# A graph network on one core: in-degrees by searching the sorted list, three pick and window buffers, and an earlier copy of edge features

## What was changed

The in-degrees no longer come from the histogram, which keeps only the source half. In the opening the first destination of each tile of 125 edges is counted by node, summed to the last tile that begins at or before each node, and that tile is gathered (98 indirect DMAs more, three gathers before each copy from block 48 on) and compared with the node. `WSLOTS = 3` buffers replace two for `win` and `pick`. ScalarE copies the edge features of chunk c + 1 before it waits for `run` of chunk c, and copies `prod` before tanh. VectorE makes the low one-hot tile right behind the sum for tanh, the high one where both were.

```diff
+KSLOTS, WSLOTS = 4, 3
 # opening, GpSimd: between the blocks
+for b in range(12 * SLOTS, NB):
+    for u in range((b - 12 * SLOTS) * 3, min((b - 12 * SLOTS + 1) * 3, UC + NB)):
+        if u < UC:
+            pool.indirect_dma_start(out=kk[:, u, :], ...)
+            continue
+        v = u - UC
+        q = v // SEARCH
...
+        pool.indirect_dma_start(
+            out=found_dst[:, q % 2, v % SEARCH, :], out_offset=None, in_=dst_tiles,
+            in_offset=bass.IndirectOffsetOnAxis(ap=last_i[:, v:v + 1], axis=0)).then_inc(dst_in[q % 2], 16)
+    duplicate(b, b % SLOTS, b // SLOTS)
 # opening, VectorE: 7 times
+def search(q):
+    at = slice(q * SEARCH, (q + 1) * SEARCH)
+    dve.wait_ge(iota_done, 6)
+    dve.wait_ge(dst_in[q % 2], 16 * SEARCH * (q // 2 + 1))
+    link.then(nc.vector.tensor_tensor(upto_node[:, :, :], found_dst[:, q % 2, :, :],
+                                      node_no[:, at].unsqueeze(2).to_broadcast([P, SEARCH, MT]), ALU.is_le))
+    nc.vector.tensor_reduce(in_tile[:, at], upto_node[:, :, :], AX.X, ALU.add).then_inc(searched, 1)
 # chunks
-lo = sb(c2, "lo", [P, 2 * G, P], BF16)
-hi = sb(c2, "hi", [P, 2 * G, NB], BF16)
+lo = sb(c2, "lo", [P, G, P], BF16)
+hi = sb(c2, "hi", [P, G, NB], BF16)
-win = sb(c2, "win", [P, 2, K, D])
+win = sb(c2, "win", [P, WSLOTS, K, D])
-pick = sb(c2, "pick", [P, 2, K * MT])
+pick = sb(c2, "pick", [P, WSLOTS, K * MT])
 # VectorE, picks
-if j >= 2 or later(c):
-    dve.wait_ge(found_mm, b - 1)
+if j >= WSLOTS or later(c):
+    dve.wait_ge(found_mm, b - WSLOTS + 1)
 # TensorE, histogram
 for g in range(G):
-    for e in range(2):
-        last = nc.tensor.matmul(hist[:, e * NB:(e + 1) * NB], lo[:, 2 * g + e, :], hi[:, 2 * g + e, :],
-                                start=False, stop=False)
+    last = nc.tensor.matmul(hist, lo[:, g, :], hi[:, g, :], start=False, stop=False)
 # ScalarE
+def take_ef(c, s, i, t0=0, t1=G):
+    act.wait_ge(ef_in[s], 16 * (i + 1))
+    act.wait_ge(prod_done, c + (1 if t0 else 0))
+    nc.scalar.copy(arg_ps[:, t0:t1, :], ef[:, s, t0:t1, :]).then_inc(ef_taken, 1)
...
-else:
-    act.wait_ge(ef_in[s], 16 * (i + 1))
-    act.wait_ge(prod_done, k)
-    nc.scalar.copy(arg_t, ef[:, s, t0:t1, :]).then_inc(ef_taken, 1)
-act.wait_ge(tanh_arg, k + 1)
-nc.scalar.activation(arg_t, arg_t, ACT.Tanh).then_inc(tanh_done, 1)
...
 nc.scalar.copy(prod[:, t0:t1, :], gs[:, s, t0:t1, D:2 * D]).then_inc(spare_ready, 1)
+act.wait_ge(tanh_arg, k + 1)
+nc.scalar.activation(arg_t, arg_t, ACT.Tanh).then_inc(tanh_done, 1)
...
+if follows:
+    take_ef(*follows)
 act.wait_ge(run_ready, k + 1)
```

More of the change, by code:

```diff
@@ L43 @@
 UC = -(-(BLOCKS * K + 1) // P)
-KSLOTS = 4
+KSLOTS, WSLOTS = 4, 3
 MADE = "made by the program itself, in these bounds"
 assert T * P == E and NB * P >= N and G * CHUNKS == T and GB * GROUPS == NB and GROUPS % 2 == 0
-assert KEYS == P and BLOCKS * K >= STEPS and FAR % 5 == 0 and FAR % 2 == 1 and PER % 2 == 0
+assert KEYS == P and BLOCKS * K >= STEPS and FAR % 5 == 0 and FAR % 2 == 1 and PER % 2 == 0 and PER % WSLOTS == 0
 def later(count):
@@ L599, in gnn_program @@
         tail = sb(ctx, "tail", [P, RW])
+        ends = sb(ctx, "ends", [P, 1 + NB])
         pe_tab = sb(ctx, "pe_tab", [1, BLOCKS * 16], U8)
@@ L657, in gnn_program @@
             LP, LB = BLOCKS // 5, 5
+            TILE_OF = T // MT
+            SEARCH = 14
             NK = TPP * MT
             blank = sb(c1, "blank", [P, BLANK])
-            key_a = sb(c1, "key_a", [P, NK], I32)
-            key_b = sb(c1, "key_b", [P, NK], I32)
+            key_ab = sb(c1, "key_ab", [P, 2 * NK], I32)
+            key_a, key_b = key_ab[:, 0:NK], key_ab[:, NK:2 * NK]
             key_c = sb(c1, "key_c", [P, NK], I32)
@@ L683, in gnn_program @@
             sp_rows = sb(c1, "sp_rows", [LP, LB, 2], I32)
+            first_low = sb(c1, "first_low", [P, TILE_OF], I32)
+            first_high = sb(c1, "first_high", [P, TILE_OF], I32)
+            node_low = kk[:, :, :].rearrange("p u e -> p (u e)")[:, 0:TILE_OF * P // 2].bitcast(BF16).rearrange("p (k j) -> p k j", j=P)
+            node_high = sb(c1, "node_high", [P, TILE_OF, NB], BF16)
+            ps_n = ps(c1, "ps_n", [P, 3, NB])
+            node_marks = sb(c1, "node_marks", [P, NB])
+            all_n = sb(c1, "all_n", [P, NB])
+            node_cum = sb(c1, "node_cum", [P, NB])
+            last_tile = sb(c1, "last_tile", [P, NB])
+            last_i = sb(c1, "last_i", [P, NB], I32)
+            node_no = sb(c1, "node_no", [P, NB], I32)
+            assert SEARCH * MT <= NK
+            found_dst = key_ab[:, 0:2 * SEARCH * MT].rearrange("p (k b e) -> p k b e", k=2, e=MT)
+            upto_node = key_c[:, 0:SEARCH * MT].bitcast(F32).rearrange("p (b e) -> p b e", e=MT)
+            in_tile = sb(c1, "in_tile", [P, NB])
+            last_ready = sem(c1, "last_ready")
+            dst_in = [sem(c1, f"dst_in{k}") for k in range(2)]
+            searched = sem(c1, "searched")
+            dst_tiles = dst.rearrange("(t e) -> t e", e=MT)
             blank_ready, keys_ready, keys_out = sem(c1, "blank_ready"), sem(c1, "keys_ready"), sem(c1, "keys_out")
@@ L797, in _ @@
                               allow_small_or_imprecise_dtypes=True).then_inc(iota_done, 1)
+                    pool.iota(node_no[:, :], [[P, NB]], base=0, channel_multiplier=1,
+                              allow_small_or_imprecise_dtypes=True).then_inc(iota_done, 1)
                     part(pool, duplicate, 1, 12)
@@ L801, in _ @@
                     pool.sem_inc(pool_past, 1)
-                    for n in range(12, 20):
-                        for u in range((n - 12) * 5, min((n - 11) * 5, UC)):
-                            pool.indirect_dma_start(
[L805 to L809, removed]
+                    pool.wait_ge(marks_mm, 2)
+                    pool.sem_inc(pool_past, 1)
+                    for b in range(12 * SLOTS, NB):
+                        for u in range((b - 12 * SLOTS) * 3, min((b - 12 * SLOTS + 1) * 3, UC + NB)):
+                            if u < UC:
+                                pool.indirect_dma_start(
+                                    out=kk[:, u, :], out_offset=None, in_=tile_keys,
+                                    in_offset=bass.IndirectOffsetOnAxis(ap=cum_i[:, u:u + 1], axis=0)).then_inc(kk_in, 16)
+                                continue
+                            v = u - UC
+                            q = v // SEARCH
+                            if v == 0:
+                                pool.wait_ge(last_ready, 1)
+                                pool.sem_inc(pool_past, 1)
+                            if q >= 2 and v % SEARCH == 0:
+                                pool.wait_ge(searched, q - 1)
+                                pool.sem_inc(pool_past, 1)
+                            pool.indirect_dma_start(
+                                out=found_dst[:, q % 2, v % SEARCH, :], out_offset=None, in_=dst_tiles,
+                                in_offset=bass.IndirectOffsetOnAxis(ap=last_i[:, v:v + 1], axis=0)).then_inc(dst_in[q % 2], 16)
+                        duplicate(b, b % SLOTS, b // SLOTS)
                     pool.wait_ge(idx_in, 64)
@@ L851, in _ @@
                     nc.tensor.matmul(ps_m[:, 2, :], ones[:, :], marks[:, :], start=True, stop=True).then_inc(cum_mm, 1)
-                    part(pe, project, 9, END)
+                    pe.wait_ge(hots_ready, 2)
+                    for k in range(TILE_OF):
+                        last = nc.tensor.matmul(ps_n[:, 0, :], node_low[:, k, :], node_high[:, k, :], start=k == 0, stop=k == TILE_OF - 1)
+                    last.then_inc(marks_mm, 1)
+                    part(pe, project, 9, 11)
+                    pe.wait_ge(marks_ready, 2)
+                    nc.tensor.matmul(ps_n[:, 1, :], upto[:, :], node_marks[:, :], start=True, stop=True)
+                    nc.tensor.matmul(ps_n[:, 2, :], ones[:, :], node_marks[:, :], start=True, stop=True).then_inc(cum_mm, 1)
+                    part(pe, project, 11, END)
                     closing(project)
@@ L907, in _ @@
                                             u_high[:, :].unsqueeze(2).to_broadcast([P, TPP, UC]), ALU.is_equal).then_inc(hots_ready, 1)
-                    part(dve, quarters, 4, 8)
+                    part(dve, quarters, 4, 6)
+                    firsts = dst_sb[:, 1:1 + T].rearrange("p (k e) -> p k e", e=MT)[:, :, 0]
+                    nc.vector.tensor_scalar(first_low[:, :], firsts, P - 1, None, ALU.bitwise_and)
+                    link.then(nc.vector.tensor_scalar(first_high[:, :], firsts, 7, None, ALU.logical_shift_right))
+                    nc.vector.tensor_tensor(node_low[:, :, :], iota_row[:, 0:P].unsqueeze(1).to_broadcast([P, TILE_OF, P]),
+                                            first_low[:, :].unsqueeze(2).to_broadcast([P, TILE_OF, P]), ALU.is_equal)
+                    nc.vector.tensor_tensor(node_high[:, :, :], iota_row[:, 0:NB].unsqueeze(1).to_broadcast([P, TILE_OF, NB]),
```

(97 more changed lines are left out.)

21 lines of the change are left out of this document (10 added, 11 removed).

## The program it belongs to

```python
# x [12500, 64]; src, dst, etype [400000], dst sorted; efeat [400000, 64]; 32 relations
h_proj = einsum('nd,rde->rne', h, relation_weight)
t_r, h_r = h_proj[etype, src], h_proj[etype, dst]
att = sum(t_r * tanh(h_r + efeat), axis=-1)
a = softmax of att over the edges of one dst
h_nb = segment_sum(h[src] * a[:, None], dst)
out = leaky_relu((h + h_nb) @ res_w1.T) + leaky_relu(h * h_nb @ res_w2.T)
x = layernorm(x + out)
# second layer: mean over in-edges, sources weighted by 1 / out-degree
rst = segment_sum((x / clip(out_degree, 1))[src], dst) / clip(in_degree, 1)
x = layernorm(x + rst)
```

## The kernel as it stood

| stretch (us) | PE busy | DVE busy | ACT busy | POOL busy | DMA share | GB/s |
|---|---|---|---|---|---|---|
| 0 to 500 (opening) | 268.85 | 207.77 | 163.63 | 155.84 | 0.93 | 347 |
| 2000 to 4000 (far) | 1405.66 | 1217.97 | 383.08 | 1391.34 | 0.60 | 165 |
| 5500 to 7000 (near) | 156.28 | 1185.30 | 349.02 | 912.32 | 0.37 | 107 |
| 7500 to 9000 (second layer) | 0.00 | 196.64 | 379.70 | 1133.99 | 0.21 | 53 |

### Its profile

One profiled execution on the slowest core, in us unless ns is written; L12 is line 12 of the kernel. 1 busy time (PEld: TensorE's weight loads), 2 busy tenths in 40 slices (PEclk: granted clock), 3 DMA queues, 4 the chain that ended last, 5 costly groups with the idle time before them and its releaser, 6 DMA issues. The chain is left out here.

```text
span 11366.9 us, 83832 instructions
## 1 busy us (share of the span) xinstructions
PE 3427.3 (30%) x19430; PEld 3091.6 (27%) x19596; DVE 5468.0 (48%) x5374; ACT 2635.4 (23%) x2315; POOL 7620.3 (67%) x8066
## 2 busy tenths in 40 slices
PE   5466666677777774111111111300000000000001
PEld 2266666666666663110010011300000000000001
DVE  4466666666666666777777777511111111111113
ACT  3211111111111112222222222322222222222221
POOL 2476666666666665656656655577777777777776
PEclk8755555555555555555555555555555555555555
DMA  9766556566665564333333333222222222222222
GB/s 359 275 168 164 165 167 166 165 165 165 166 166 164 165 164 131 104 107 108 104 103 111 104 103 102 47 52 55 52 52 52 52 52 52 52 52 54 53 52 50
DMA packets 1327104, 1319.07 MB, mean 116 GB/s; under 512 B 1051736, under 2 KB 1097720, under 8 KB 1313994
## 3 DMA queue, kind: packets, MB, share of 16 engines
q1 hardware_dynamic: 1038169, 748.56, 22.0%
q0 software_dynamic: 251552, 361.81, 14.4%
q10 hardware_dynamic: 37344, 208.28, 4.7%
HBM read 774.76 MB, written 543.26 MB: 116 GB/s over the span
## 5 line engine op out<-in xcount | busy, mean ns | idle before, releaser
L1122 POOL DMA_INDIRECT gs<-table,idx_s x3125 | 3049.7, 976 | 1881.1 <-issue 953.5
L1481 POOL DMA_INDIRECT gy<-ytab,idx x3125 | 2948.5, 944 | 1011.8 <-issue 952.0
L1425 PEld LDWEIGHTS banks<-win,pick 128*125 128x125 f32 x9900 | 2149.1, 331 | 349.5 <-issue 324.8
L1425 PE MATMUL banks<-win,pick 128*125 (+1 forms) x9900 | 2120.7, 413 | 199.5 <-DVE pick L1180 199.5
L1516 DVE TENSOR_TENSOR_SCAN run<-keep,add 128x1664 f32<-128x1664 f32 (+1 forms) x126 | 453.2, 3597 | 3013.7 <-ACT add L1546 3013.7
L1126 POOL DMA_INDIRECT gd<-table,idx_d x1375 | 1300.6, 946 | 419.0 <-issue 419.0
L1180 DVE TENSOR_TENSOR pick<-keyb,banks 128x1875 f32<-128x1875 uint8 x330 | 695.1, 2106 | 1342.7 <-PE banks L1430 1342.2
L540 PE MATMUL ps_cm<-tail,mask_m 128*128 128x64 f32 x196 | 43.6, 423 | 4004.6 <-DVE mask_m L475 4004.6
L1408 PE MATMUL banks<-hi,lo 128*128 128x98 bf16 x6250 | 506.8, 274 | 2410.7 <-DVE hi L1166 2410.7
L1408 PEld LDWEIGHTS banks<-hi,lo 128*128 128x128 bf16 x6250 | 495.7, 140 | 2423.8 <-DVE hi L1166 2423.8
L540 PEld LDWEIGHTS ps_cm<-tail,mask_m 128*128 128x128 f32 x196 | 42.3, 331 | 4005.9 <-DVE mask_m L475 4005.9
(11 more groups left out here) (242 smaller groups left out, 4518.9 us busy)
## 6 DMA issues: line engine op xcount, KB each, us to landing
proj_d<-found SPq DMA_DIRECT2D x330, 512.0 KB, 4.0
win<-table SPq DMA_DIRECT2D x660, 240.0 KB
table<-rows SPq DMA_DIRECT2D x98, 1536.0 KB, 10.7
sums<-rowbuf ACTq DMA_DIRECT2D x124, 825.0 KB, 4.6
ef<-in_edge_attr_dram SPq DMA_DIRECT2D x125, 800.0 KB, 4.6
sums<-rowbuf ACTq DMA_DIRECT2D x124, 800.0 KB, 3.5
keyb<-step_keys SPq DMA_DIRECT2D x332, 234.4 KB, 4.8
gd<-proj_d SPq DMA_DIRECT2D x70, 800.0 KB, 5.1
```

The costliest lines, as they stand in the source:

```text
L1122: pool.indirect_dma_start(out=gs[:, s, g, :], out_offset=None, in_=table_vec, in_offset=bass.IndirectOffsetOnAxis(ap=idx_s[:, s, g:g + 1], ...
L1425: nc.tensor.matmul(acc[k][0:MT, bass.ds(slots[t] * D, D)], pick[:, k, t * MT:(t + 1) * MT], win[:, k, bass.ds(at_w, 1), :].rearrange("p o ...
L1481: pool.indirect_dma_start(out=gy[:, s, g, :], out_offset=None, in_=ytab, in_offset=bass.IndirectOffsetOnAxis(ap=idx[:, s, g:g + 1], axis=0 ...
```

## Measured

Faster: a run takes 7.3% less time than it did.

The kernel after takes 10535.58 us (median of 4 runs, 10534.63 to 10535.69) against 11365.69 us before: a ratio of 0.9269, 95% interval 0.9253 to 0.9285. Its profiled execution took 10535.53 us, its span is 10533.7 us.

The account below looks back on a forecast made before the run. It took GpSimd's waits for VectorE's indices to bound the near stage and TensorE to pace the far one, with table stores bounding the opening: 11367 - 530 - 300 + 45 - 5, about 10580 us, range 10470 to 10760.

Parts of the forecast that it names:

- The near stage, step by step: Near stage, 70 chunks: GpSimd stops waiting for indices and the stage becomes gather-bound, 7.6 us a chunk, about 530 us saved.
- How the near stage would get there: Near stage: halved one-hots take 6 us off VectorE, earlier edge-feature copies 4.5 us, 10.5 us against a wait of 8.
- The far stage: Far stage, 55 chunks: from 70.6 to 65 us a chunk, 5.5 times 55, about 300 us saved.
- What frees the far stage: Far stage, paced by TensorE: half the histogram saves it 2 us; a third buffer removes the pick wait and part of others.
- The opening: Opening, bound by table stores: 98 more GpSimd gathers make about 5.4 us a block against some 4.5, plus 45 us.
- The end: Count at the end of the kernel: saves a few us, entered as 5 us; the layers behind don't change.
- The sum: Whole kernel: 11367 - 530 - 300 + 45 - 5, about 10580 us.

## Review

### Why the prediction was right, and what in it was not

The measured outcome has one main cause: VectorE, held up in the far stage by its to and fro with TensorE, used to write the next indices only after GpSimd had run out of them; now it writes them before GpSimd needs them, so both edge stages run at the pace of GpSimd's gathers, 1.25 us apiece in the near stage, 1.30 in the far one (duration and issue together). GpSimd's wait for indices fell from 304.6 to 1.5 us in a 1500 us stretch of the near stage and from 185.9 us to none in 2000 us of the far one. The change has four parts there: half the one-hot work, a third buffer for picks and windows, ScalarE's earlier copies, and the one-hots made in two places, the low ones where VectorE had been waiting. None of the first three carries this alone, as each can be missed: against 10535.58 us with everything, the kernel took 10528.55 us with two buffers put back, 10538.25 us with ScalarE's old order, 10560.03 us with the whole histogram's work, and 11086.62 us with all three undone; two of the three at a time were not undone. The half histogram with ScalarE's order reaches as far as everything: without the third buffer and with the one-hots in their old place the kernel took 10521.7 us. What the half histogram does with none of the others was not run.

- The near stage, step by step: GpSimd would stop waiting, 7.6 us a chunk, 530 us. It was 567 us, so the mechanism held and the term was 37 us too small. The chunk went from 38.7 to 31.2 us inside the stage; most of the rest lies at its start, which the product of 70 chunks with the inner pace did not hold. There GpSimd waited twice for indices, 39.0 and 30.6 us (before, 4300 to 4450 us), and 22.7 us in all after (4050 to 4200 us).
- How the near stage would get there: 6 us less on VectorE and 4.5 us less waiting for ScalarE, together more than 8 us. This step missed: it counted the two as needed together, and with ScalarE's old order put back the near stage took 2211.1 us instead of 2210.0. The step left out that the low one-hots moved to where VectorE had been waiting 3 us for the copy of `prod`; with everything else undone that alone was worth 206 us over 70 chunks, 2.9 us each. 6 and 2.9 are already over 8; and 4.5 and 2.9, with the whole histogram's work put back, are half a microsecond short of it, which is what GpSimd then still waited a chunk (25.3 us in 47.4 chunks).
- The far stage: 65 us a chunk, 300 us. Measured 3564.0/55 = 64.8 us and 277.8 us. The chunk after was right, near GpSimd's floor; the term was 22 us too large because the inner pace of before (70.6 us) was taken for its mean, 3841.8/55 = 69.9 us.
- What frees the far stage: the prediction said that half the histogram brings 2 us of TensorE and that the third buffer takes the waits. This step failed. With two buffers put back the kernel took 10528.55 us, no slower than with three; and with three buffers but the whole histogram's work the far stage took 3540.2 us. Either is enough (ScalarE's order was in place in both), because either leaves VectorE idle for gathered rows: 26.9 us a chunk with both, 13.3 us with two buffers, 20.1 us with the whole histogram's work. Counting only TensorE's 2 us, the prediction overlooked that 6 us less of VectorE between picks also shorten TensorE's waits for them: 83.9 us in 2000 us before, 6.3 us with the half histogram, two buffers and the one-hots in their old place.
- The opening: +45 us by 98 more gathers on GpSimd, +25.9 measured. The direction was right, and the place by the profile (GpSimd's busy time about doubled or more in every window of 50 us from 250 to 450 us). The term was too large: it put about 0.9 us on each of 50 blocks. By the rows of GpSimd, 108.0 of the 137.7 us that the gathers take with the idle time before them fell into waits that had been there before.
- The end: -5 us, measured -14.3 us; nothing was run on why.
- The sum: 790 us less predicted, 833.2 us less measured in the spans. The time, 10535.58 us, lies 44 us under the forecast of 10580. The misses of near, opening and end all lie on one side, that of the far stage on the other.

That GpSimd's floor is what is left was tested by taking 24 of 25 edges out of the one-hots: VectorE's busy time fell from 1183.50 to 915.92 us in 1500 us of the near stage, and the near stage from 2210.0 to 2201.7 us only.

### What to carry to other kernels

When an engine waits w us a chunk for a chain, price each part of a change against w by itself: once they reach w together, what is beyond it is worth nothing. Here, of three parts, leaving away any one cost at most 25 us of 833, and only a run with all of them undone showed what they hold together. Look also at where work was moved: one-hots of the same cost placed into existing waits were worth 306 us in both stages together, with VectorE's work a chunk as before. And add the issue time to the busy time of an engine that issues gathers before asking which engine is the bottleneck.

### What the runs showed of the hardware that was not expected

A gather on GpSimd has a median of 945 ns, but some take up to 2.6 us. The timeline of the kernel after in a far chunk (start, duration, engine, instruction) shows when:

```profile
2501.49 1.82 DVE L1281 TENSOR_TENSOR gd<-gd,ef 128x1600 f32<-128x1600 f32 x1 [27.17 <-DMA gd<-table,idx_d]
2501.64 2.50 POOL L1208 DMA_INDIRECT gd<-table,idx_d  x1 [0.31 <-issue]
...
2503.24 2.10 DVE L1260 TENSOR_TENSOR pick<-keyb,banks 128x1875 f32<-128x1875 uint8 x1
...
2504.44 0.94 POOL L1204 DMA_INDIRECT gs<-table,idx_s  x1 [0.30 <-issue]
...
2515.20 1.82 DVE L1304 TENSOR_TENSOR prod<-gd,gs 128x1600 f32<-128x1600 f32 x1
2515.68 2.15 POOL L1208 DMA_INDIRECT gd<-table,idx_d  x1 [0.30 <-issue]
```

The two long gathers, 1.56 and 1.21 us over the usual 0.94, lie across the two VectorE instructions that read both inputs from SBUF (`gd` with `ef`, `gd` with `gs`). The gather at 2504.44 starts under a pick, whose one input is in PSUM, and has its 0.94 us. In the near stage, where both of those sums take one input from PSUM (`banks`), the mean gather is 945 ns; in the far stage it is 992.5 ns, so these collisions are worth about 2750 x 47.5 ns = 131 us (an estimate).

A count over all gathers of the trace says the same without a mean. In the far stage of the kernel after, 108 of 2750 gathers took over 1 us, two a chunk in 54 of the 55 chunks. Every one of them started under one of those two VectorE instructions and ended 0.81 to 0.83 us after it did; they are 129 us over 945 ns apiece, and no other gather there took more than 0.98 us. In the near stage, 192 gathers started under the same two sums with one input in PSUM, and none took more than 0.96 us. By the Trainium skill (GPSIMD Engine Reference, Key points) GpSimd shares its SBUF interfaces with VectorE and contends with instructions that have two SBUF inputs; the trace agrees, with the 2.50 and 2.15 us above. It also explains why runs that do less or other work on VectorE differ by 10 to 50 us in the far stage although GpSimd waits for nobody: each has 108 such gathers as well, but they meet those instructions at other moments. The excess is 129 us in the kernel after, 116 with two buffers, 108 with the whole histogram's work and 79 with the one-hots of one edge in 25; the differences to 129, 13, 21 and 50 us, stand against 12.0, 23.8 and 48.6 us measured. That the second input in SBUF is what counts is read from these traces; no run moved an input of a far chunk to PSUM to test it.
